# The experts' bias matmul on 128 rows, one more image's statistics on VectorE, and a new order of the steps

## The edit

Three things are edited. `b2hl` and `cTh` get 128 partitions, of which the rows from 24 on are zero: GpSimd clears `b2hl` among its first constants and `cTh` with the margins before `s_stats`, and ScalarE's first write to `cTh` waits for that signal. The low image of pair 13 gets its statistics from two moments operations of VectorE, issued in the turn of pair 14, and no longer from a sum in its residual and ScalarE's square at the end. And `ORDER` is a new list of the same 718 steps. Of the list the diff below shows the stretches from the statistics to the first chain's experts; the rest of it reorders the same steps within the same chains.

```diff
--- before.py
+++ after.py
@@ -104,91 +104,91 @@
 ORDER = """
-    scale_w1 0 0, window_rstd 0 0, window_rstd 0 1, turn_windows 0 0, batch_norm 0 0, scale_w2 0 0, clip 0 0,
-    window_rstd 0 2, clip 0 1, batch_norm 0 1, batch_norm 0 2, batch_norm 0 3, clip 0 2, clip 0 3, turn_windows
-    0 1, turn_windows 0 2, window_sum 0 0, window_sum 0 1, turn_windows 0 3, window_var 0 0, window_var 0 1,
-    window_sum 0 2, window_sum 0 3, high_w1 0 0, window_var 0 2, window_var 0 3, normalise 0 0, normalise 0 1,
-    normalise 0 2, clip 1 0, normalise 0 3, clip 1 1, clip 1 2, clip 1 3, square_windows 0 0, square_windows 0
-    1, scale_queries 0 0, window_rstd 0 3, scale_keys 0 0, add 0 0, queries 0 0, add 0 1, add 0 2, add 0 3,
-    low_w1 0 0, add 0 4, keys 0 0, spread_rstd 0 0, turn_windows 1 0, turn_windows 1 1, square_windows 0 2,
-    window_sum 1 0, add 0 5, square_windows 0 3, batch_norm 1 0, batch_norm 1 1, batch_norm 1 2, batch_norm 1 3,
-    add 0 6, window_sum 1 1, add 0 7, window_var 1 0, window_rstd 1 0, window_var 1 1, window_sum 1 2,
-    window_sum 1 3, window_rstd 1 1, keep_rstd 0 0, window_var 1 2, turn_windows 1 2, turn_windows 1 3,
-    window_rstd 1 2, score 0 0, normalise 1 0, normalise 1 1, window_var 1 3, normalise 1 2, band 0 0, band 0 1,
-    queries 1 0, band_max 0 0, window_rstd 1 3, band_max 0 1, put_queries 0 0, subtract_max 0 0, subtract_max 0
-    1, score 0 1, square_windows 1 0, square_windows 1 1, score 0 2, score 0 3, keep_warm 0 0, square_windows 1
...
-    0, top 0 0, tanh 1 4, weigh_values 0 1, gap 0 0, sum 0 2, tanh 1 5, tanh 1 6, high_x2 0 0, top_index 0 0,
-    add_values 0 1, score 1 7, keep_probs 0 1, chosen 0 0, inverse 0 2, tilt 0 0, turn_t1 0 1, weights 0 0, sum
-    0 3, round_weights 0 0, rest_weights 0 0, inverse 0 3, divide 0 2, divide 0 3, turn_weights 0 0, t1_sum 0 1,
-    up 0 1, up 0 2, t1_var 0 1, tanh 1 7, exp 0 3, band 1 0, gate 0 0, t1_normalise 0 1, band_max 1 0,
-    turn_scores 1 0, up 0 3, subtract_max 1 0, gelu 0 0, low_x2 0 1, copy_weights 0 0, turn_probs 0 2, turn_x2 0
-    1, widen 0 1, widen 0 2, residual 0 1, logit_sum 0 1, up 0 4, up 0 5, top 0 1, gap 0 1, top_index 0 1,
-    t1_rstd 0 1, add_values 0 2, chosen 0 1, keep_scores 1 0, tilt 0 1, weights 0 1, square_t1 0 1, low_t1 0 2,
-    round_weights 0 1, logits 0 1, weigh_values 0 2, weigh 0 0, weigh 0 1, weigh 0 2, up 0 6, up 0 7, t1_sum 0
-    2, rest_weights 0 1, t1_var 0 2, keep_weights 0 0, gelu 0 1, gelu 0 2, gelu 0 3, weigh 0 3, keep_probs 0 2,
-    turn_t1 0 2, sum 1 0, t1_normalise 0 2, high_x2 0 1, weigh 0 4, weigh 0 5, weigh 0 6, low_x2 0 2, residual 0
-    2, gelu 0 4, weigh 0 7, gelu 0 5, exp 1 0, logit_sum 0 2, inverse 1 0, down 0 0, down 0 1, down 0 2,
...
+    batch_norm 0 0, scale_w1 0 0, scale_w2 0 0, window_rstd 0 0, batch_norm 0 1, batch_norm 0 2, batch_norm 0 3,
+    batch_norm 1 0, batch_norm 1 1, batch_norm 1 2, turn_windows 0 0, turn_windows 0 1, turn_windows 0 2, clip 0
+    0, clip 0 1, clip 0 2, clip 0 3, window_rstd 0 1, clip 1 0, clip 1 1, clip 1 2, window_sum 0 0, window_rstd
+    0 2, window_rstd 0 3, window_var 0 0, clip 1 3, window_sum 0 1, window_var 0 1, turn_windows 0 3, window_sum
+    0 2, window_sum 0 3, window_var 0 2, window_var 0 3, queries 0 0, keys 0 0, normalise 0 0, square_windows 0
+    0, normalise 0 1, normalise 0 2, turn_windows 1 0, normalise 0 3, batch_norm 1 3, window_sum 1 0,
+    scale_queries 0 0, scale_keys 0 0, add 0 0, square_windows 0 1, square_windows 0 2, square_windows 0 3,
+    high_w1 0 0, low_w1 0 0, add 0 1, square_windows 1 0, add 0 2, add 0 3, add 0 4, keep_rstd 0 0, put_queries
+    0 0, add 0 5, add 0 6, square_windows 1 1, add 0 7, window_sum 1 1, window_var 1 0, spread_rstd 0 0,
+    square_windows 1 2, window_var 1 1, window_sum 1 2, window_sum 1 3, square_windows 1 3, turn_windows 1 1,
+    window_var 1 2, window_var 1 3, turn_windows 1 2, window_rstd 1 0, normalise 1 0, normalise 1 1, tanh 0 0,
+    tanh 0 1, normalise 1 2, turn_windows 1 3, band 0 0, keep_warm 0 0, tanh 0 2, tanh 0 3, score 0 0, score 0
+    1, band 0 1, score 0 2, band_max 0 0, score 0 3, queries 1 0, band_max 0 1, tanh 0 4, tanh 0 5, tanh 0 6,
+    tanh 0 7, score 0 4, score 0 5, score 0 6, subtract_max 0 0, score 0 7, keep_scores 0 0, band 0 2, exp 0 0,
+    subtract_max 0 1, sum 0 0, band 0 3, exp 0 1, inverse 0 0, divide 0 0, scale_queries 1 0, scale_keys 1 0,
+    turn_scores 0 0, sum 0 1, keys 1 0, window_rstd 1 1, keep_rstd 1 0, spread_rstd 1 0, window_rstd 1 2,
+    window_rstd 1 3, put_queries 1 0, add 1 0, add 1 1, inverse 0 1, band_max 0 2, widen 0 0, band_max 0 3,
...
+    residual 0 0, logit_sum 0 0, top 0 0, subtract_max 0 2, top_index 0 0, turn_x2 0 0, add_values 0 1, low_w2 0
+    0, gap 0 0, score 1 5, score 1 6, logits 0 0, subtract_max 0 3, chosen 0 0, weigh_values 0 1, sum 0 2, score
+    1 7, tilt 0 0, turn_t1 0 1, turn_weights 0 0, up 0 0, up 0 1, weights 0 0, sum 0 3, round_weights 0 0,
+    rest_weights 0 0, t1_sum 0 1, inverse 0 2, divide 0 2, inverse 0 3, turn_scores 1 0, high_x2 0 0, t1_var 0
+    1, band 1 0, keep_probs 0 1, up 0 2, t1_normalise 0 1, tanh 1 7, turn_x2 0 1, band_max 1 0, divide 0 3, exp
+    0 2, subtract_max 1 0, gate 0 0, keep_scores 1 0, exp 0 3, low_x2 0 1, residual 0 1, turn_probs 0 2,
+    copy_weights 0 0, up 0 3, up 0 4, logit_sum 0 1, top 0 1, logits 0 1, square_t1 0 1, top_index 0 1,
+    weigh_values 0 2, router_halves 0 0, keep_weights 0 0, gap 0 1, gelu 0 0, gelu 0 1, chosen 0 1, gelu 0 2,
+    high_x2 0 1, up 0 5, tilt 0 1, up 0 6, keep_probs 0 2, up 0 7, gelu 0 3, gate 0 1, down 0 0, gelu 0 4,
+    add_values 0 2, gelu 0 5, weights 0 1, turn_t1 0 2, up 1 0, high_t1 0 2, copy_weights 0 1, weigh 0 0, low_t1
+    0 2, gelu 0 6, round_weights 0 1, weigh 0 1, rest_weights 0 1, down 0 1, weigh 0 2, weigh 0 3, square_t1 0
...
 """
@@ -211,7 +211,7 @@
 
 CONST_LOADS = 20
 
-POOL_WA, POOL_PADS, POOL_IDENT, POOL_ALL = 1, 2, 6, 21
+POOL_WA, POOL_PADS, POOL_IDENT, POOL_ALL = 1, 2, 6, 22
 
 
 def build(nc, x, w1, w2, gamma1, beta1, gamma2, beta2, Wt, Wx, bh, Wa, ba, router_w,
@@ -271,7 +271,7 @@
         b2f = sb("b2f", [STACK, P])
         b2hi = sb("b2hi", [STACK, P], F16)
         b2low = sb("b2low", [STACK, P])
-        b2hl = sb("b2hl", [STACK, P], F16)
+        b2hl = sb("b2hl", [P, P], F16)
         b2rows = sb("b2rows", [STACK, 2])
         w1hl = sb("w1hl", [P, 2, EXPERTS, P], F16)
         w2f = sb("w2f", [P, EXPERTS, P])
@@ -279,8 +279,8 @@
         bnp = sb("bnp", [P, 4])
         bna = sb("bna", [P, 2, 2])
         bnv = sb("bnv", [P, 2, 5])
-        halves1, halves2 = 2 * (PAIRS - len(LOW_SUMMED)), 4
-        summed1, summed2 = PAIRS + len(LOW_SUMMED), IMAGES - 2
+        halves1, halves2 = 2 * (PAIRS - len(LOW_SUMMED)), 6
+        summed1, summed2 = PAIRS + len(LOW_SUMMED), IMAGES - 3
         stats = sb("stats", [P, halves1 * 6 + IMAGES * 3])
         moments = stats[:, halves1 * 6:].rearrange("p (m s) -> p m s", s=3)
         sums = sb("sums", [P, 2, IMAGES])
@@ -338,7 +338,7 @@
         rstd2, at = shared(arena, at, [TOK, 2, LT])
         xhl, at = shared(arena, at, [P, 2, 2 * HALF], F16)
         cT, at = shared(arena, at, [EXPERTS, 2, HALF])
-        cTh, at = shared(arena, at, [STACK, 2, HALF], F16)
+        cTh, at = shared(arena, at, [P, 2, HALF], F16)
         tw, at = shared(arena, at, [TOK, LT, STACK])
         tw_high, at = shared(arena, at, [TOK, LT * EXPERTS], F16)
         logits, at = shared(arena, at, [TOK, LT, EXPERTS])
@@ -472,7 +472,7 @@
 
         def sums_2(g, high):
 
-            return g if high else LAST + g
+            return g if high else LAST + g - (g == LAST - 1)
 
         def split_at(v):
 
@@ -651,6 +651,7 @@
                          allow_small_or_imprecise_dtypes=True))
 
 
+            link(g_.memset(b2hl[:, :], 0.0))
             link(g_.memset(b2rows[:, :], 1.0))
             link(g_.affine_select(out=b2rows[:, 0:1], in_=b2rows[:, 0:1], compare_op=ALU.is_gt, fill=0.0,
                                   base=2 * EXPERTS, pattern=[[0, 1]], channel_multiplier=-1))
@@ -681,13 +682,13 @@
             link(g_.tensor_tensor(b2low[:, :], b2f[:, :], b2hi[:, :], ALU.subtract))
             link(g_.tensor_tensor(b2f[:, :], b2hi[:, :], b2rows[:, 0:1].to_broadcast([STACK, P]), ALU.mult))
             link(g_.tensor_tensor(b2low[:, :], b2low[:, :], b2rows[:, 1:2].to_broadcast([STACK, P]), ALU.mult))
-            g_.tensor_tensor(b2hl[:, :], b2low[:, :], b2f[:, :], ALU.add).then_inc(s_fwok, 1)
+            g_.tensor_tensor(b2hl[0:STACK, :], b2low[:, :], b2f[:, :], ALU.add).then_inc(s_fwok, 1)
             g_.tensor_tensor(edges[:, :, :], edges[:, :, :], ba_t[:, 0:1].unsqueeze(2).to_broadcast([TILE, NT, BAND]),
                              ALU.add).then_inc(s_fwok, 1)
             bn_rstd(1)
 
             for v in (tokens[:, :, 0:EDGE], tokens[:, :, EDGE + T:], q4[:, 0:QPAD], q4[:, QPAD + HALF:],
```

(12 more changed lines are left out.)

118 lines of the change are left out of this document (57 added, 61 removed).

## Where the time went without the edit

| | before |
|---|---|
| median of three runs | 288.49 us |
| profiled execution, its time | 287.23 us |
| span of its slowest core (core 4) | 285.5 us |
| spans of the eight cores | 282.2 to 285.5 us |
| TensorE busy | 258.2 us (90%) |
| VectorE busy | 243.8 us (85%) |
| ScalarE busy | 209.6 us (73%) |
| GpSimd busy | 58.4 us (20%) |

### Profiler output for the unedited kernel

One profiled execution on the slowest core, in us unless ns is written; L12 is line 12 of the kernel. 1 busy time (PEld: TensorE's weight loads), 2 busy tenths in 40 slices (PEclk: granted clock), 3 DMA queues, 4 the chain that ended last, 5 costly groups with the idle time before them and its releaser, 6 DMA issues.

```text
span 285.5 us, 5090 instructions; the slowest of 8 cores (282.2 to 285.5 us)
## 1 busy us (share of the span) xinstructions
PE 258.2 (90%) x1681; PEld 149.9 (53%) x1681; DVE 243.8 (85%) x609; ACT 209.6 (73%) x388; POOL 58.4 (20%) x75
## 2 busy tenths in 40 slices
PE   5799999997999999987669596979999999999995
PEld 2455555564555555545433251645665666665552
DVE  1489999998799999876999899887989889898785
ACT  1349999892579999998699589975647775776752
POOL 8300000005000000001575586311061210200000
PEclk9999999999999999999999999997999999999999
DMA  6999999200000000000000000071506346073470
GB/s 160 295 323 319 330 325 311 63 2 0 0 0 5 0 2 0 0 2 2 0 3 0 2 0 0 5 171 55 227 5 252 84 175 239 19 254 107 153 282 28
DMA packets 12202, 30.00 MB, mean 105 GB/s; under 512 B 2216, under 2 KB 6032, under 8 KB 12176
## 3 DMA queue, kind: packets, MB, share of 16 engines
q1 hardware_dynamic: 12176, 29.69, 31.9%
HBM read 27.98 MB, written 1.71 MB: 104 GB/s over the span
## 4 chain that ended last, share of the span: by engine, by line
PE 60%; DVE 15%; ACT 10%; DMA 7%; issue 6%; POOL 2%; SPq 0%; DVEq 0%; ACTq 0%; POOLq 0%
PE psX L1558 12%; PE psA L1347 8%; PE psW L1347 6%; PE psF L1347 6%; PE psX L1347 6%; DMA arena<-in_x_dram 4%; DVE arena L532 4%; ACT arena L862 4%; DMA arena<-token_weights 2%; ACT arena L759 2%; PE psA L1533 2%; PE psX L1533 2%; PE psX L1535 2%; PE psX L1534 2%; PE psA L1534 2%
## 5 line engine op out<-in xcount | busy, mean ns | idle before, releaser
L759 ACT ACTIVATE arena<-arena 128x784 bf16<-128x784 f32 (+1 forms) x52 | 44.0, 847 | 0.4
L1289 DVE TENSOR_TENSOR arena<-arena 128x392 f32<-128x392 f32 x64 | 35.5, 586 | 5.2 <-PE psX L1558 2.7
L1558 PE MATMUL psX<-arena,w2f 128*128 128x392 f32 x92 | 39.2, 525 | 0.8 <-DVE arena L1289 0.7
L755 ACT ACTIVATE arena<-arena 128x784 f16<-128x784 f32 (+1 forms) x34 | 27.5, 810 | 0.4
L1347 PE MATMUL psW<-arena 128*128 128x392 f16 x144 | 25.8, 333 | 1.8 <-DVE arena L972 1.8
L1347 PE MATMUL psA<-arena 128*128 128x392 f16 x144 | 25.8, 332 | 1.6 <-DVE arena L972 1.6
L1347 PE MATMUL psX<-arena 128*128 128x392 f16 x144 | 25.8, 332 | 0.1
L1347 PE MATMUL psF<-arena 128*128 128x392 f16 x144 | 25.8, 332 | 0.0
L862 ACT ACTIVATE arena<-arena,bh 128x1568 f32<-128x1568 f32 x16 | 24.6, 1593 | 1.4 <-DVE arena L532 1.4
L675 POOL TENSOR_TENSOR bnv<-bnv,neg_half 128x1 f32<-128x1 f32 x2 | 1.2, 576 | 115.1 <-DVE bnv L1047 115.1
L930 ACT ACTIVATE arena<-psA,rwT 128x392 f32<-128x392 f32 x32 | 18.6, 580 | 4.0 <-PE psA L1535 3.7
(11 more groups left out here) (228 smaller groups left out, 603.9 us busy)
## 6 DMA issues: line engine op xcount, KB each, us to landing
arena<-token_weights SPq DMA_DIRECT2D x16, 784.0 KB, 6.7
arena<-in_x_dram SPq DMA_DIRECT2D x15, 784.0 KB, 18.7
out_dram<-arena SPq DMA_DIRECT2D x7, 196.0 KB, 7.7
arena<-in_L_conv_w_dram SPq DMA_DIRECT2D x2, 576.0 KB, 11.8
w1f<-in_L_ffn_w_dram SPq DMA_DIRECT2D x1, 512.0 KB, 17.6
w2f<-in_L_ffn_w_dram SPq DMA_DIRECT2D x1, 512.0 KB, 17.0
arena<-in_x_dram SPq DMA_DIRECT2D x1, 420.0 KB, 6.8
arena<-in_x_dram SPq DMA_DIRECT2D x1, 364.0 KB, 8.0
```

The costliest lines, as they stand in the source:

```text
L755: a_.activation(halves_of(conv1[:, 2 * g + 1, :])[:, h0:h1], halves_of(rounded[:, g % 2, :])[:, h0:h1], ACT.Copy, bias=-ROUND_EVEN, accum_ ...
L759: return a_.activation(squares, v, ACT.Square, accum_out=sums[:, 1, n:n + 1])
L1289: v_.tensor_tensor(weighed[:, v % WEIGHED_RING, :], hidden[:, v % HIDDEN_RING, :], spread[:, b % SPREAD_RING, j * HALF:(j + 1) * HALF], AL ...
L1558: mm(acc[:, 0:HALF], w2f[:, j, :], weighed[:, v % WEIGHED_RING, :], start=False, stop=(j == EXPERTS - 1)).then_inc(s_down, 1)
```

## Forecast, written ahead of the run

TensorE was taken to bound the kernel, with 60% of the chain, and the slowest core to set the time. 287.23 - 2.25 - 0.5 - 0.5 = 283.98, with 1.26 for clock falls 285.2; own range 283.6 to 286.6, overall 282.8 to 287.8.

## Timing with the edit

The kernel now needs 0.7% less time.

The changed kernel takes 285.26 us (median of 20 runs, 284.04 to 287.53), the kernel before, run beside it, 287.39 (20 runs). The ratio is 0.993, with a 95% interval of 0.9912 to 0.9948: about 2.0 us faster. Measured a second time it took 284.74 against 287.57, ratio 0.9907 (0.9886 to 0.9927). Medians here take in every execution; ratios and their intervals leave out those in which the cores of one die ran slower, so a ratio can differ a little from that of two medians. The forecast of 285.2 is met, but not in every term: it took 3.3 off a base of 288.49, and the change took 2.1 off a base of 287.39. The 1.26 that was added to the profiled execution for falls of the clock was too much by 1.1, and that hid a gain that was too large by as much. That the sum lands within 0.1 of the median is luck.

What follows compares the result with a forecast made beforehand.

Steps and rivals of the forecast that it cites:

- What bounds the kernel: Whole kernel: TensorE has 60% of the chain of waits, bounds convolutions and experts; the slowest core's clock falls set the time.
- Bias on 128 rows: Experts' stage: weight loads run ahead, saving 0.30 at each of eight bias matmuls, counted as seven and a half; -2.25 us.
- The test that I set myself: Experts' stage, undisturbed core: prediction falls if 82.4 us from first to last bias shrinks by less than 1.5.
- Statistics and the order as far as the first weighing: From the second convolution's end to the first weighing: net -0.5 us, with ends -1.04 and +0.6.
- the walk: From statistics to first weighing: engines' step lists compared and followed with today's durations; first weights some 0.3 us earlier.
- Two clears: GpSimd's clears of bias weights and expert weights' stack: the latter lasts 0.68 but is hidden; 0, bounds 0 and +0.7.
- The margin of 1.05 grows: Before the first window transpose: GpSimd is done at 131.50, TensorE starts at 132.55; the slack grows rather than shrinks.
- Order among the experts: Experts' stage: same 64 up and 64 down matmuls, no long TensorE gaps to win; 0, ends -1 and +1.
- Clock: First transposes fill TensorE's 2.37 us idle before the reciprocal roots' spread; a fall costs about 1.5; -0.5, between 0 and -1.5.
- A: Bias matmuls: rows don't matter, the gaps belong to something that stays; bias part 0, total 287.5 us; chance 0.14.
- B: Statistics' whole 1.04 comes through and no core falls before 150 us; total 283.5 us; chance 0.15.
- C: Attention: moved 20-matmul warm-up at low clock takes 3.3 more, delaying first score and tanh; total 289.5 us; chance 0.09.

Runs made afterwards that it cites:

- statistics alone: Kernel before with only the statistics of one more image moved to VectorE, bias and order unchanged: 286.44 us, ratio 0.9962.
- rows and statistics: Kernel before with the 128-row bias, its clears and the VectorE statistics, in the old order: 284.84 us, ratio 0.9922.
- the rows alone: Kernel before with only the 128-row bias and its two clears, statistics and order unchanged: 286.21 us, ratio 0.9944.
- the order alone: Kernel before with only the new order of steps, bias and statistics unchanged: 287.09 us, ratio 0.998.
- the kernel with the early transpose: Old order with 128-row bias and VectorE statistics, second half's first clip and window transpose moved ahead of first normalise and root spread: 285.15 us, ratio 0.9896.

## Review

### Why the prediction came out

*What bounds the kernel.* Right in the main: the experts' stage pays most of what TensorE saves, 2.0 of eight times 0.30. But the slowest core is made by more than the clock; its inputs and its spreads by DMA stay as they were. Of the 3.0 between cores 7 and 0 before, 0.8 lie ahead of the first aggregation (64.9 and 64.1) and 2.2 with the two falls.

*Bias on 128 rows, -2.25.* Right in mechanism: 0.30 per bias, as worked out. The term was mis-sized by what the stage passes on: it shows -0.1 ahead of the first bias, -1.7 from the first to the last and -0.2 behind it, so -2.0 with the clear left out. Chain by chain (statistics alone against rows and statistics, core 0 of both) six of the seven intervals between two biases shrink by 0.23 to 0.30, and the one from the third to the fourth is 14.86 in both. There TensorE loses 0.13 behind the bias, at a down whose second pass comes later than elsewhere, and 0.18 in a wait for ScalarE's gelu; rows and statistics, core 0:

```profile
215.94 0.34 PE L1538 MATMUL psA<-arena,w1hl 128*128 128x392 f16 x1 [0.18 <-ACT arena L932]
```

The test that I set myself (the stage shrinks by 1.5 or more) fails with the whole change, 82.3 to 81.1, since the order takes 0.4 of it back; with the rows alone it holds, 82.3 to 80.6.

*Statistics and the order as far as the first weighing, -0.5.* The sum is right: 1.05 gained, 0.6 lost by the first weights, 0.1 gained behind them where I had 0.2, and the first weighing comes 125.8 behind the first aggregation instead of 126.3. The wait for the spread ahead of it is core 4's alone; on the other seven cores before VectorE isn't idle there. That the three batch norms ahead of the first squares take back half is right: the spread of the roots comes 11.3 behind the aggregation instead of 10.7. So is the first half's end, 0.95 earlier than before (its kept scores 29.4 behind the aggregation instead of 29.3), where I had 0.9. And the first weights come 0.4 earlier, where I had 0.3. But the loss between the two isn't where the walk had put it. The gap behind the index search is 1.6 later and costs nothing by itself: VectorE is busy without a break from there to the rounded weights. The loss begins on VectorE; after, core 1, in order of time:

```profile
165.19 0.17 DVE L1213 RECIPROCAL arena<-arena 112x4 f32<-112x4 f32 x1
165.28 0.45 DVE L1204 TENSOR_REDUCE arena<-arena 112x4 f32<-112x128 f32 x2
165.64 0.28 DVE L1216 TENSOR_TENSOR arena<-arena 112x128 f32<-112x128 f32 x1
165.84 0.68 DVE L1169 TENSOR_TENSOR arena<-psW,arena 128x512 f32<-128x512 f32 x1
166.44 0.56 DVE L1220 TENSOR_TENSOR arena<-psA,arena 128x392 f32<-128x392 f32 x1
```

Five steps stand here ahead of the first value add (166.44), where before one of 0.28 stood; it comes 39.4 behind the aggregation instead of 38.3. ScalarE's square of t1 is 0.6 later for it, four tanh follow that back to back, and the rounding of x2 behind them starts at 48.3 instead of 47.7. That is read from the trace; the experiment that moved the rounding only met the next queue.

*Two clears, 0.* Wrong in its reason. "The margin of 1.05 grows" spoke of GpSimd's signal; the cost is on VectorE, 0.3 in the old order and mostly hidden in the new one. The upper end of 0.7 covered it.

*Order among the experts, 0.* It costs 0.4; inside the range of 1, but it was the term to look at more closely. One wait in it is new: behind the second chain's bias the first down starts at 0.53 instead of 0.17 (changed kernel, core 1) or 0.43 instead of 0.27 (the order alone), held up by VectorE's weighing. Where the rest goes is open.

*Clock, -0.5.* Fewer cores below 1.00 in 133 to 145: right, and more than said. In the profiles of six kernels with the old places of transpose and warm-up 29 of 48 cores fall in 138 to 147, in six with the new list none of 48. The price of 1.5 for one fall was too high for the early one: in the kernel before the first weights come at 53.4 without a fall, at 54.2 with an early one, at 54.65 with a late one alone (core 5) and at 55.6 with both. In the new list the late fall stays (14 of 32 cores in four profiles, 25 of 48 in the six of the old places) but costs only 0.1 to 0.3. The fall that made core 4 the slowest, said to stay, is on no other of those 48 cores and on none of the 48 of the new list. Which step of the new list keeps the clock up behind 144 us no run shows by itself. Yet little of this arrives in the time, because the new list pays 0.9 of work for it: rows and statistics alone have 215.4 in the sum of the table and the whole change 216.1, at medians of 284.84 and 285.26.

*Rivals.* A (the rows don't matter) falls with the step at 64 rows. B (all arrives) is excluded by the order's own price. C did not happen here: the clock is 1.00 in 138 to 147 us on all eight cores. A slower kernel came when the warm-up moved ahead of GpSimd's rounding, by a wait that C didn't have.

### What to carry to other kernels

A matmul whose contraction uses few rows among neighbours of 128 can cost more than its duration shows (0.30 more for each here): look at the starts on both sides and at when its load begins, and fill it with zeros past 64 rows if the clear is cheap. Price a saving by what the stage passes on, and a moved step by every in-order queue that it passes and by who makes its operands; a warm-up is a reader like any other. Read a change of order by stage on an undisturbed core and by the number of cores that fall, since it may buy the one with the other and leave the median where it was.

### What was not expected of the hardware

A clear on GpSimd stretches a simple VectorE operation beside it from 0.49 to 0.82. The step for short contractions lies between 64 and 65 rows: 0.26 on either side below, 0.17 above, with the matmul at 0.33 in both. And a gap that is filled need not save the clock: in the kernel with the early transpose it came some 6 us later on two of eight cores, behind the next gap.
